# Attention of an audio tower on one core: the units of a step dealt to its three passes in another way

## The chip, the cores and the metric

One core of a Trainium2 chip runs the whole program. The metric is device time in microseconds, the median of several executions. TensorE's clock has two levels, 2.4 and 1.2 GHz; the profile lists which share of full speed was granted.

## What is computed

The reference, cut to what matters (B=16 items, T=750 tokens, D=128, H=8 heads, E=8 experts):

```python
# 1: embedding of time differences, smoothed forward and backward (alpha 0.1), then linear
x_smooth = (ewma(x_emb) + flip(ewma(flip(x_emb)))) * 0.5
h = x_smooth @ W_lin.T + b_lin
# 2: retention with decay per head, gated
x = layernorm(h)
q, k, v = x @ wq.T + bq, x @ wk.T + bk, x @ wv.T + bv
scores = einsum('bihd,bjhd->bhij', q, k) / sqrt(DH) * decay    # decay where j >= i
out = einsum('bhij,bjhd->bihd', scores, v)
h = h + silu(x @ wg.T + bg) * out
# 3: experts choose tokens (softmax over tokens, top 1024), two layers with gelu, added back
h = h + ffn(layernorm(h))
```

## The kernel before

Stage 1 (everything up to the rows that the experts take) runs over the 16 items as a pipeline of steps n = -1 to 17; stage 2 (threshold search, gather, experts) follows behind a barrier. Only stage 1 is touched.

An item's 750 tokens are six chunks of 125, worked off in three batches of two chunks, last chunks first. In step n the item n ("own") goes through its batches, item n+1 ("after") gets its queries, keys, values and gate, item n-1 ("before") its output rows, and item n-2 ("last") its second layer norm. Each engine has its own written-out order (`step` in the engine's block), in three passes divided by blank lines; pass one begins with scores of batch 1 of the own item, pass two with batch 2, pass three with batch 0 of the next.

The units on TensorE: `scores` (16 matmuls into ps_score, L417), `values` (the state's part L435, then prob times v, L445), `feature_units` of one half of the tokens (q and k, L485), `token_units` and the last tokens (k and v by token, L490), gate (L508), `state_unit` (L520), `output_units` (L530, L536), and in some steps `norm_units`, `variance_unit`, `spread_units` for the next block of four items. Units other than scores take turns on four PSUM banks: `unit_order` lists them in TensorE's order, `claim` makes each wait until the unit four places ahead has been read out. `values` of batch 0 waits for the state (`state_done`).

After a scores unit, ScalarE copies the upper heads' half to prob (`copy_scores`, L625) and GpSimd multiplies that half by the decay mask in place (`mask_high`, L721); VectorE multiplies the lower half from PSUM (`mask_low`, L845). The next scores unit waits for both reads. ScalarE also copies features, tokens (`values_out`, L656), gates, output rows (`rows`) and logits; VectorE makes keys (L881), states (products L865, scan L872), gated outputs (`gated_out`, L858), the second norm's statistics and `finish_rows` (L906, L908); GpSimd also has `decay_gate` (L746), `first_rstd` (L732) and `second_rstd` (L740). Every four items the smoothing (`smooth_diff` L785, scans L792 and L796, `smooth_sum` L802) and the first norm of the next block are spread over steps: smoothing at n = 2 and 6, norm products at -1, 3, 7, variances at 0, 4, 8, powers at 1, 5, 9, spread of the deviations at 2, 6, 10. SyncE's queue loads the items (`load`, e_in and r_in) and stores the rows from two row buffers.

## Time and profile before

| | us |
|---|---|
| median of 3 executions | 655.21 (653.1 to 656.19) |
| the profiled execution | 656.03, span 654.2 |
| stage 1 in it | up to 345.5 |
| first scores of items 0, 1 and 15 | 49.73, 67.26, 316.17 |

Busy time over the span: TensorE 535.9 us (82%), VectorE 400.9 (61%), ScalarE 285.8 (44%), GpSimd 354.5 (54%). Every view is of one profiled execution. In the timeline a row holds the start, the time from the first start to the last end of a group of equal instructions, the engine, the source line, what it writes and reads, and in brackets the engine's idle time ahead of it with what ended it. In the view by stretch a row holds start and end of the stretch, its length, each engine's busy time with its instructions, and the mean granted clock (PEclk, 1.00 is 2.4 GHz).

### The profile page before, as it was taken

To read this page: it belongs to the slowest core of one execution; us is meant where nothing else is said; L and a number is where in the kernel's file an instruction comes from. 1 tells how busy PE (TensorE), PEld (TensorE's weight loads), DVE (VectorE), ACT (ScalarE), POOL (GpSimd) and SP (SyncE) were. 2 spreads that over 40 slices of the span, in tenths; PEclk is the share of its full clock that TensorE was granted. 3 is DMA by queue.
4 is the path that set the end of the run, shared out by engine and by line. 5 is a ranking of instruction groups with operands and counts; after the bars stand their busy time and mean duration, and the time that the engine had idled before them with its cause. 6 is when DMAs were issued, how large, how long until landed. Compare 5 with 4: busy or idle time off the path is not lost. (4 is left out here: it accounts for less than half of the span.)

```text
span 654.2 us, 15115 instructions
## 1 busy us (share of the span) xinstructions
PE 535.9 (82%) x6275; PEld 369.9 (57%) x6275; DVE 400.9 (61%) x813; ACT 285.8 (44%) x614; POOL 354.5 (54%) x242
## 2 busy tenths in 40 slices
PE   5998989999899989999947886269798788798580
PEld 2545666676566666666735554246675664674450
DVE  6206468756786576666746887946777777662110
ACT  1045554545555465555413453025354536446430
POOL 8305554557665485555530000424678878878855
PEclk9999987988899899999985998557797797897795
DMA  6030012212132223222124000001444443434322
GB/s 232 8 77 1 3 49 56 77 45 75 49 82 68 74 63 80 75 75 58 52 74 123 2 0 2 13 23 39 58 83 59 63 87 41 81 81 40 46 25 24
DMA packets 45144, 37.05 MB, mean 57 GB/s; under 512 B 5842, under 2 KB 39186, under 8 KB 44948
## 3 DMA queue, kind: packets, MB, share of 16 engines
q1 hardware_dynamic: 33236, 25.82, 14.8%
q0 software_dynamic: 11264, 8.72, 10.4%
q10 hardware_dynamic: 576, 1.54, 0.6%
q8 instruction: 50, 0.82, 0.5%
q14 instruction: 18, 0.15, 0.1%
HBM read 12.86 MB, written 16.96 MB: 46 GB/s over the span
## 5 line engine op out<-in xcount | busy, mean ns | idle before, releaser
L721 POOL TENSOR_TENSOR prob<-prob,cst 125x1000 f32<-125x1000 f32 x48 | 102.4, 2133 | 107.9 <-ACT prob L625 107.9
L1323 POOL DMA_INDIRECT taken<-rows_dram,idx x64 | 66.1, 1033 | 110.5 <-DVE idx L1504 91.6
L1343 POOL DMA_INDIRECT out<-y,idx_add x64 | 100.9, 1576 | 29.8 <-issue 18.6
L625 ACT COPY prob<-ps_score 125x1000 f32<-125x1000 f32 x48 | 47.6, 993 | 102.3 <-PE ps_score L417 102.3
L1228 PE MATMUL bank<-takenT,w_sb 128*128 128x512 f32 x128 | 77.0, 737 | 8.5 <-issue 8.1
L1491 DVE TENSOR_TENSOR slot_hot<-numbers,bank 125x4096 bf16<-125x4096 bf16 x18 | 78.9, 4413 | 0.0
L845 DVE TENSOR_TENSOR prob<-ps_score,cst 125x1000 f32<-125x1000 f32 x48 | 57.5, 1198 | 33.2 <-PE ps_score L417 33.1
L1237 PEld LDWEIGHTS bank<-w_sb,hidden 128*128 128x128 f32 x512 | 58.4, 192 | 3.8 <-issue 3.8
L417 PE MATMUL ps_score<-q_pair,k_feat 32*125 32x250 f32 x768 | 58.5, 420 | 1.1 <-DVE prob L845 1.1
L1237 PE MATMUL bank<-w_sb,hidden 128*128 128x128 f32 x512 | 58.5, 275 | 0.0
L445 PE MATMUL bank<-prob,v_split 125*32 125x125 f32 x1536 | 56.6, 292 | 0.4 <-POOL prob L721 0.4
L1228 PEld LDWEIGHTS bank<-takenT,w_sb 128*128 128x128 f32 x128 | 25.9, 231 | 42.7 <-issue 24.9
L858 DVE TENSOR_TENSOR attn<-bank,gate 128x250 f32<-128x250 f32 x48 | 19.9, 415 | 47.8 <-PE bank L445 47.7
L1304 ACT ACTIVATE hidden<-bank,b_sb 128x512 f32<-128x512 f32 x64 | 43.1, 687 | 13.2 <-PE bank L1228 13.1
L1193 PE MATMUL bank<-block_val,slot_hot 125*128 125x16 bf16 x768 | 28.1, 179 | 24.5 <-DVE slot_hot L1491 24.5
L445 PEld LDWEIGHTS bank<-prob,v_split 125*32 125x32 f32 x1536 | 42.3, 117 | 10.3 <-issue 9.8
L1541 DVE TENSOR_TENSOR y_sum<-bank,b_sb 128x512 f32<-128x512 f32 (+1 forms) x17 | 11.2, 660 | 58.7 <-PE bank L1237 58.7
L1273 ACT ACTIVATE takenN<-taken 128x128 f32<-128x128 f32 x64 | 26.1, 482 | 45.4 <-DMA taken<-rows_dram,idx 45.4
L417 PEld LDWEIGHTS ps_score<-q_pair,k_feat 32*125 32x125 f32 x768 | 36.8, 197 | 14.4 <-issue 11.1
L746 POOL TENSOR_TENSOR gate<-gate,cst 128x750 f32<-128x750 f32 x16 | 27.5, 1719 | 30.0 <-ACT gate L642 30.0
L1193 PEld LDWEIGHTS bank<-block_val,slot_hot 125*128 125x128 bf16 x768 | 27.4, 118 | 25.8 <-DVE slot_hot L1491 22.0
L435 PE MATMUL bank<-q,state 32*32 32x125 f32 x640 | 29.9, 295 | 12.4 <-ACT q L616 12.4
(178 smaller groups left out, 972.1 us busy)
## 6 DMA issues: line engine op xcount, KB each, us to landing
rows_dram<-row_sb SPq DMA_DIRECT2D x16, 404.3 KB
out<-row_sb SPq DMA_DIRECT2D x16, 375.0 KB
w_sb<-in_L_ffn_W SPq DMA_DIRECT2D x16, 256.0 KB
r_in<-smooth SPq DMA_DIRECT2D x32, 93.8 KB, 3.5
e_in<-s_norm SPq DMA_DIRECT2D x32, 93.8 KB, 2.1
cst<-in_consts SPq DMA_DIRECT2D x1, 1674.5 KB
xin<-in_x ACTq DMA_DIRECT2D x4, 375.0 KB, 7.6
taken<-rows_dram,idx POOLq DMA_INDIRECT x64
```

The source lines that it names most:

```text
L417: m = pe.matmul(ps_score[0:C, g, t * 2 * C:(t + 1) * 2 * C], k_feat[it % 2][rows, mine], q_pair[it % 2][rows, :, mine], start=True, stop=T ...
L445: m = pe.matmul(out[rows, t * C:(t + 1) * C], v_split[it % 2][:, first_of(b) + t, e * D + 32 * g:e * D + 32 * g + 32], prob[no % 2][:, g, ...
L625: act.copy(prob[no % 2][:, 2:4, :, :, :].rearrange("p g t e i -> p g (t e i)"), ps_score[0:C, 2:4, 0:BATCH * 2 * C]).then_inc(high_copied, 1)
L721: pool.tensor_tensor(high, high, const("mask", C).rearrange("p (g i) -> p g i", g=4)[:, 2:4, :].unsqueeze(2) .broadcast_to([C, 2, BATCH, 2 ...
L845: dve.tensor_tensor(prob[no % 2][:, 0:2, :, :, :].rearrange("p g t e i -> p g t (e i)"), ps_score[0:C, 0:2, 0:BATCH * 2 * C].rearrange("p ...
L1193: m = pe.matmul(ps_idx[:, 0:2 * G], slot_hot[it.slot][:, t // RUN, :, t % RUN], block_val[it.slot][:, t // RUN, :, t % RUN], start=(t == 0 ...
L1228: pe.matmul(ps_H[u % 2][:, :], w1_sb[it.slot][:, f * 128:(f + 1) * 128], takenT[:, k * 512:(k + 1) * 512], start=True, stop=True).then_inc ...
L1237: m = pe.matmul(ps[:, (g - lo) * D:(g - lo + 1) * D], hidden[:, f, g * 128:(g + 1) * 128], w2_sb[it.slot][:, f, :], start=(f == 0), stop=( ...
L1304: act.activation(hidden[:, f, k * 512:(k + 1) * 512], ps_H[u % 2][:, :], ACT.Gelu, bias=b1_sb[it.slot][:, f:f + 1]).then_inc(hidden_done, 1)
L1323: pool.indirect_dma_start(out=taken[it.slot][:, g, :], out_offset=None, in_=rows_dram[:, :], in_offset=bass.IndirectOffsetOnAxis(ap=idx[it ...
L1343: pool.indirect_dma_start(out=out_rows[:, :], out_offset=bass.IndirectOffsetOnAxis(ap=idx_add[it.slot][:, g:g + 1], axis=0), in_=y[it.slot ...
L1491: dve.tensor_tensor(slot_hot[it.slot][:, runs, :, :], slot_nos.broadcast_to([C, n, 128, RUN]), slots[:, runs].broadcast_to([C, n, 128, RUN ...
```

## The change

TensorE's pass one gets the state unit of the own item (it stood in pass three of the step before), the gate (now one matmul group on each of two row groups) and the second half of the features; pass two keeps two of three token units and gets the first half of the features; pass three gets the last token unit. The spread of deviations goes from pass one to behind the second-pass values. The bank order follows. On VectorE states come first in the step, the keys of pass two come ahead of mask_low, the third key product and the second norm move a pass, and the smoothing's two scans are done in two steps (forward at n = 2 and 6, backward and sum at 3 and 7). On ScalarE and GpSimd the counterparts move likewise; `second_rstd` stands behind `decay_gate`, `keep_logits` behind `rows`. There are three row buffers. The counts of instructions stay.

```diff
+ROW_BUFFERS = 3
@@ unit_order
+        if own:
+            order += [("s", n)]
         if after:
-            order += [("q0", n + 1), ("k0", n + 1), ("q1", n + 1), ("k1", n + 1)]
-        if n in SPREAD_AT:
-            order += [("r0", SPREAD_AT[n]), ("r1", SPREAD_AT[n])]
+            order += [("g0", n + 1), ("g1", n + 1), ("q1", n + 1), ("k1", n + 1)]
         if own:
             order += [("a0", n)]
         if after:
-            order += [("u0", n + 1), ("u1", n + 1), ("u2", n + 1), ("g0", n + 1), ("g1", n + 1)]
+            order += [("u0", n + 1), ("u1", n + 1)]
         if n in VARIANCE_AT:
             order += [("w", VARIANCE_AT[n])]
+        if after:
+            order += [("q0", n + 1), ("k0", n + 1)]
         if own:
             order += [("a1", n)]
+        if n in SPREAD_AT:
+            order += [("r0", SPREAD_AT[n]), ("r1", SPREAD_AT[n])]
         if after:
-            order += [("s", n + 1)]
+            order += [("u2", n + 1)]
@@ TensorE: scores, values
-                if b == 0:
-                    pe.wait_ge(read["k1"], it + 1)
+                if b < 2:
+                    pe.wait_ge(read[f"k{1 - b}"], it + 1)
...
                     pe.wait_ge(state_done, it + 1)
-                    for k in range(3):
-                        pe.wait_ge(read[f"u{k}"], it + 1)
@@ TensorE: the gate by itself
+            def gate_units(it):
+                slot = it % PER_BLOCK
+                pe.wait_ge(e_loaded[slot], (it // PER_BLOCK + 1) * 64)
+                for k, at in enumerate((0, 64)):
+                    pe.matmul(claim(f"g{k}", it)[:, 0:HALF * C], w_raw[at:at + CH + 2, 3, :],
+                              e_in[slot][at:at + CH + 2, half_of(k)], start=True, stop=True).then_inc(filled[f"g{k}"], 1)
@@ TensorE: step
                     scores(own, 1)
+                    state_unit(own)
                 if after is not None:
-                    feature_units(after, 0)
+                    gate_units(after)
                     feature_units(after, 1)
-                if n in SPREAD_AT:
-                    spread_units(SPREAD_AT[n])
                 if own is not None:
                     values(own, 0)
...
                     token_units(after)
-                    last_tokens_and_gate(after)
                 if n in VARIANCE_AT:
                     variance_unit(VARIANCE_AT[n])
+                if after is not None:
+                    feature_units(after, 0)
                 if own is not None:
                     values(own, 1)
+                if n in SPREAD_AT:
+                    spread_units(SPREAD_AT[n])
...
                     scores(after, 0)
-                    state_unit(after)
+                    last_token_unit(after)
@@ ScalarE: step
-                    features(after, 0)
+                    gates(after)
                     features(after, 1)
-                if n in SPREAD_AT:
-                    keep_rstd(SPREAD_AT[n])
...
                     values_out(after, 0)
                     values_out(after, 1)
-                    values_out(after, 2)
-                    gates(after)
+                    features(after, 0)
+                if n in SPREAD_AT:
+                    keep_rstd(SPREAD_AT[n])
 
                 if after is not None:
                     copy_scores(after, 0)
-                if last is not None:
-                    keep_logits(last)
+                    values_out(after, 2)
                 if before is not None:
                     rows(before, 0)
                     rows(before, 1)
+                if last is not None:
+                    keep_logits(last)
@@ GpSimd: step
-                if last is not None:
-                    second_rstd(last)
...
                     decay_gate(after)
+                if last is not None:
+                    second_rstd(last)
@@ VectorE: step, as it stands after
                if own is not None:
                    states(own)
                    mask_low(own, 1)
                if normed_now and normed_now > 1:
                    smooth_backward(normed_now)
                if own is not None:
                    gated_out(own, 0)

                if after is not None:
                    keys(after, 0)
                    keys(after, 1)
                if own is not None:
                    mask_low(own, 2)
                if n in SPREAD_AT:
                    spread_rstd(SPREAD_AT[n])
                if n in VARIANCE_AT:
                    variances(VARIANCE_AT[n])
                if last is not None:
                    norm_stats(last, 0)
                    norm_stats(last, 1)
                    norm_moments(last)
                if own is not None:
                    gated_out(own, 1)
                if n in SPREAD_AT:
                    norm_rows(SPREAD_AT[n])

                if after is not None:
                    mask_low(after, 0)
                if normed_now and normed_now > 1:
                    smooth_sum(normed_now)
                if after is not None:
                    keys(after, 2)
                if normed_now:
                    norm_products(normed_now)
                if j:
                    smooth_diff(j)
                    smooth_forward(j)
                if last is not None:
                    finish_rows(last)
                if own is not None:
                    gated_out(own, 2)
```

## Rows read from the trace of the kernel before

**Rows 1.** The page: granted clock in 40 equal slices of the span, in tenths.
```profile
PEclk9999987988899899999985998557797797897795
```
**Rows 2.** View by stretch: start, steps, all fourteen, from second scores to second scores.
```profile
49.73:70.66 20.93, 19.23 (x322) 12.81 (x321) 13.08 (x19) 9.24 (x20) 9.09 (x6) 0.92 0.01 2
...
87.30:110.49 23.19, 21.39 (x283) 14.70 (x279) 16.77 (x33) 10.36 (x24) 10.72 (x6) 0.71 0.21 53
...
165.03:184.45 19.42, 17.36 (x282) 12.21 (x278) 16.39 (x33) 10.23 (x24) 11.52 (x6) 0.91 0.22 55
...
238.94:256.85 17.91, 15.86 (x282) 11.27 (x278) 12.73 (x29) 10.13 (x24) 9.95 (x6) 1.00 0.27 68
...
273.09:289.32 16.23, 15.03 (x277) 10.65 (x273) 11.26 (x26) 9.39 (x22) 9.39 (x5) 1.00 0.29 75
...
70.66:321.79 251.13, 231.72 (x3863) 163.78 (x3859) 172.67 (x375) 133.90 (x313) 148.19 (x79) 0.94 0.24 62
```
**Rows 3.** Timeline of a plain step (pass three of step 11, then step 12).
```profile
267.47 1.13 PE L417 MATMUL ps_score<-q_pair,k_feat 32*125 32x250 f32 x16
...
268.53 0.56 PE L520 MATMUL bank<-v_split,k_tok 125*32 125x32 f32 x40
...
269.02 0.96 PE L530 MATMUL bank<-h_w,r_in 33*125 33x136 f32 x12
...
269.74 2.13 POOL L721 TENSOR_TENSOR prob<-prob,cst 125x1000 f32<-125x1000 f32 x1 [1.51 <-ACT prob L625]
269.78 0.32 DVE L865 TENSOR_TENSOR products<-bank,cst 128x160 f32<-128x160 f32 x1
...
270.13 2.08 DVE L872 TENSOR_TENSOR_SCAN state<-cst,products 128x160 f32<-128x160 f32 x1
...
273.22 0.42 DVE L858 TENSOR_TENSOR attn<-bank,gate 128x250 f32<-128x250 f32 x1 [1.01 <-PE bank L445]
...
274.14 1.53 PE L485 MATMUL bank<-e_in,w_raw 34*128 34x375 f32 x8
...
276.63 0.44 PE L435 MATMUL bank<-q,state 32*32 32x125 f32 x8 [0.95 <-ACT q L616]
...
278.00 1.13 PE L417 MATMUL ps_score<-q_pair,k_feat 32*125 32x250 f32 x16
...
282.12 0.66 PE L435 MATMUL bank<-q,state 32*32 32x125 f32 x16
...
283.70 0.49 PE L417 MATMUL ps_score<-q_pair,k_feat 32*125 32x250 f32 x4
```
**Rows 4.** Timeline: VectorE and GpSimd side by side; last the power's line (min/median/max ns).
```profile
181.10 2.13 POOL L721 TENSOR_TENSOR prob<-prob,cst 125x1000 f32<-125x1000 f32 x1 [0.57 <-ACT prob L625]
...
182.38 1.20 DVE L872 TENSOR_TENSOR_SCAN state<-cst,products 128x160 f32<-128x160 f32 x1
...
101.09 1.71 DVE L792 TENSOR_TENSOR_SCAN fwd<-keep,diff 128x750 f32<-128x750 f32 x1
...
91.64 0.93 DVE L785 TENSOR_TENSOR diff<-xin 128x749 f32<-128x749 f32 x1
91.80 1.95 POOL L740 TENSOR_TENSOR row_sb<-moments,cst 125x6 f32<-125x6 f32 x1
...
L740 POOL TENSOR_TENSOR row_sb<-moments,cst x16: 1326/1327/1947, 91.8 to 339.1; 125x6 f32<-125x6 f32 x16
```
**Rows 5.** Timeline: token units in the first step, and the wait behind them.
```profile
43.11 1.34 PE L490 MATMUL bank<-w_raw,e_in 34*125 34x256 f32 x9
...
45.27 0.90 PE L508 MATMUL bank<-e_in,w_raw 34*128 34x375 f32 x2 [0.17 <-ACT v_split L656]
```
**Rows 6.** Timeline: the last item's third scores unit.
```profile
324.23 1.13 PE L417 MATMUL ps_score<-q_pair,k_feat 32*125 32x250 f32 x16
```
**Rows 7.** View by stretch: two stretches of the same length behind spread units.
```profile
170.25:173.66 3.41, 3.41 (x52) 2.46 (x56) 1.38 (x4) 1.17 (x3) 1.23 (x1) 0.50 0.12 28
...
241.93:245.34 3.41, 2.02 (x46) 1.63 (x46) 2.29 (x12) 3.29 (x9) 2.74 (x2) 1.00 0.34 94
```

More of the change, by code:

```diff
@@ L200, in program @@
         logits = sb("logits", [C, NC, B * E])
-        row_sb = [sb(f"row_sb{k}", [C, NC, ROW]) for k in range(2)]
+        row_sb = [sb(f"row_sb{k}", [C, NC, ROW]) for k in range(ROW_BUFFERS)]
         stage1 = ExitStack()
@@ L287, in program @@
         logits_kept = sem("logits_kept")
-        h2_out = [sem(f"h2_out{k}") for k in range(2)]
-        rows_out = [sem(f"rows_out{k}") for k in range(2)]
+        h2_out = [sem(f"h2_out{k}") for k in range(ROW_BUFFERS)]
+        rows_out = [sem(f"rows_out{k}") for k in range(ROW_BUFFERS)]
         block = nc.Block()
@@ L348, in step @@
                 if last is not None:
-                    slot = last % 2
+                    slot = last % ROW_BUFFERS
                     sp.wait_ge(row_done, last + 1)
@@ L353, in step @@
                 if before is not None:
-                    slot = before % 2
+                    slot = before % ROW_BUFFERS
                     sp.wait_ge(read["o1"], before + 1)
@@ L610, in features @@
                 act.wait_ge(filled[f"q{k}"], it + 1)
-                if k == 0 and it >= 2:
+                if k == 1 and it >= 2:
                     act.wait_ge(valued, batch_no(it - 1, 0))
@@ L903, in finish_rows @@
             def finish_rows(it):
-                row = row_sb[it % 2]
+                row = row_sb[it % ROW_BUFFERS]
                 dve.wait_ge(rstd2_done, it + 1)
@@ L933, in step @@
                 if own is not None:
+                    states(own)
                     mask_low(own, 1)
+                if normed_now and normed_now > 1:
+                    smooth_backward(normed_now)
+                if own is not None:
+                    gated_out(own, 0)
+                if after is not None:
+                    keys(after, 0)
+                    keys(after, 1)
+                if own is not None:
+                    mask_low(own, 2)
+                if n in SPREAD_AT:
+                    spread_rstd(SPREAD_AT[n])
+                if n in VARIANCE_AT:
+                    variances(VARIANCE_AT[n])
                 if last is not None:
@@ L938, in step @@
                     norm_moments(last)
+                if own is not None:
+                    gated_out(own, 1)
+                if n in SPREAD_AT:
+                    norm_rows(SPREAD_AT[n])
+                if after is not None:
+                    mask_low(after, 0)
+                if normed_now and normed_now > 1:
+                    smooth_sum(normed_now)
+                if after is not None:
+                    keys(after, 2)
+                if normed_now:
+                    norm_products(normed_now)
                 if j:
                     smooth_diff(j)
-                if n in SPREAD_AT:
-                    norm_rows(SPREAD_AT[n])
-                if own is not None:
-                    gated_out(own, 0)
-                if own is not None:
-                    mask_low(own, 2)
-                if after is not None:
-                    for k in range(3):
-                        keys(after, k)
-                if n in VARIANCE_AT:
-                    variances(VARIANCE_AT[n])
-                if j:
                     smooth_forward(j)
@@ L957, in step @@
                 if own is not None:
-                    gated_out(own, 1)
-                if after is not None:
-                    mask_low(after, 0)
-                    states(after)
-                if n in NORM_AT:
-                    norm_products(NORM_AT[n])
-                if j:
-                    smooth_backward(j)
-                if own is not None:
                     gated_out(own, 2)
-                if j:
-                    smooth_sum(j)
-                if n in POWER_AT:
-                    spread_rstd(POWER_AT[n])
             all_steps(step)
@@ L1325, in take @@
                         in_offset=bass.IndirectOffsetOnAxis(ap=idx[it.slot][:, g:g + 1], axis=0)).then_inc(taken_in[it.slot][g // 4], 16)
-            for k in range(2):
-                pool.wait_ge(rows_out[k], 16 * B // 2)
-                pool.wait_ge(h2_out[k], 16 * B // 2)
+            for k in range(ROW_BUFFERS):
+                pool.wait_ge(rows_out[k], len(range(k, B, ROW_BUFFERS)) * 16)
+                pool.wait_ge(h2_out[k], len(range(k, B, ROW_BUFFERS)) * 16)
             take(item(0))
```

34 lines of the change are left out of this document (15 added, 19 removed).

## The prediction

> **What bounds the kernel now.** I read the page's clock line first [rows 1]: it shows slices under full speed inside the first half, where TensorE has work all the time. The change touches only that half (attention, up to 345.6 us). Then I cut the attention into its steps with the view of busy time by stretch, from one step's second scores unit to the next one's [rows 2]. A plain step, with nothing of the smoothing in it, takes 16.23 us with TensorE busy for 15.03 of them; the fourteen steps 1 to 14 take 251.13. So 251.13 - 14 x 16.23 = 23.9 us are extra, in the steps that also spread, smooth, normalise or take variances. Part of it is half clock: a mean of 0.94 over 251.13 us means some 30 us at the lower of its two levels (1.2 instead of 2.4 GHz). Its price: steps 2 and 6 do the same work; they have 13.4 and 3.5 us of half clock and take 23.19 and 19.42, so 3.77 us for 9.9: 0.38 per us, some 11 us in all.
>
> The timeline of the plain step 12 [rows 3] gives the units' prices as start to start: scores 1.06 (267.47 to 268.53), the state unit 0.49 (the outputs start at 269.02; its own row is 0.56 long), eight feature matmuls 1.53, so half of them 0.77 or a little less; a values unit 1.58 in passes two and three (282.12 to 283.70), 1.38 in pass one (276.63 to 278.00). Two waits stand in the step: 0.95 for ScalarE's copy of q ahead of the first values, and the one inside the tokens and gates. By passes, cut at 267.47, 273.09, 278.00 and 283.70, the step is 4.91 (first) + 5.70 (second) + 5.62 (third).
>
> **The state scan's price.** The scan (line 872) is 2.08 us long in the row, and the change puts it on TensorE's path: state unit, products, scan, first values. Read so, the change is worth nothing. But the scan is not that long. It starts 0.39 after GpSimd's mask multiply and ends 0.34 after the multiply's end (269.74 + 2.13 = 271.87; 270.13 + 2.08 = 272.21). Where it started late in a multiply it took 1.20 and again ended 0.35 after it [rows 4]; the other fourteen scans end so too. Its own time is about 0.36, which also follows from the 750-column scan (1.71 x 160/750 = 0.365). It waits for GpSimd to finish. The reverse is there too: a diff of two SBUF tensors started 0.16 before GpSimd's power and took 0.93, as the other one does, and the power took 1.95 where its median is 1.33. Whoever starts first keeps the other out for a whole instruction.
>
> **Pass one after the change**, from the start of scores(n,1): state unit at 1.06, its end at 1.62, products at about 1.68, scan at 1.68 + 0.35 = 2.03 (products to scan as in rows 3). GpSimd's multiply of that scores unit can start at 269.74 - 267.47 = 2.27. So the scan is ahead by 0.24 us, ends at about 2.39, and the multiply waits 0.1. Gates (the shape of features, now on two row groups at once) run from 1.55 to 2.3, half the features to 3.05; ScalarE has copied the first gate out by then, which frees the bank of the first values. Values start at about 3.05, not held by the scan, and end at 4.43 (4.91 before).
> **Pass two**: scores 1.06, tokens, features, then values once the token bank is copied out: 2.16 after the tokens' start, as in the first step, where VectorE and ScalarE were free [rows 5]. 1.06 + 2.16 + 1.58 = 4.80 (5.70). VectorE now does the keys ahead of mask_low, which makes that mask some 1.8 us later; it still ends about 0.6 before the next scores want it.
> **Pass three** loses the state unit (0.49) and gains the last token unit, four matmuls on one row group, one after another: about 0.96 (nine of them, two abreast, are 1.34 long with the tail [rows 5], 0.22 a pair). 5.62 - 0.49 + 0.96 = 6.09.
> Step: 15.32 against 16.23, so -0.91, and 14 x 0.91 = **-12.7 us**.
>
> Moved waits and what queues behind them: finish_rows (two SBUF inputs, so it waits for a multiply) ends about 0.7 before VectorE must take gated_out and states of the next step; keep_logits behind it on ScalarE ends before the next score copy; second_rstd goes behind decay_gate on GpSimd, which is busy for 9.39 of a plain step's 16.23 us [rows 2]. On SP the load of a block's first item waits for the rows of deviations about a pass longer; its four transfers land about when the gates want them, and some lateness would be seen as a wait of the gates. All this at nothing, with 0.7 as the least cover; without it each tenth is a tenth a step, and past 1.4 the scan loses its place (first rival). The mask behind keys and the third row buffer cost nothing in the loop: no row of a middle step shows ScalarE waiting for a buffer, so nothing is won either.
>
> **Steps with more in them**, after: *spread* (2, 6, 10): transposes now follow the second-pass values, and the outputs wait for ScalarE's copy of the deviations, behind norm_stats and gated_out: about 0.8 + 0.9 = 1.7; alone it cost 17.91 - 16.23 = 1.68 before [rows 2], so no gain. *Smoothing* (2, 6): diff (0.93) and the forward scan (1.71) stand in pass three ahead of finish_rows, gated_out and the next states, and each waits for GpSimd; the next states then come about 1.2 late and lose their place to the multiply: I take 2.7 at steps 3 and 7, and with TensorE idle that long one fall of the clock each, 3.4 us at 0.38 = 1.3. *Norm* (3, 7): smooth_sum (as long as diff, 0.93) stands ahead of keys and waits for the multiply (up to 2.13); the norm units wait for it: 1.5 of work and 1.6 of waiting, 3.1. *Variance* (4, 8): 0.9, since the token wait now runs beside it, and 0.2 for a chance of the clock. Sum 3 x 1.7 + 2 x 4.0 + 2 x 3.1 + 2 x 1.1 = 21.5 against 23.9: **-2.4**. Bounds: 14 (no clock falls, VectorE wins the port) and 32 (as much half clock as now).
>
> **Both ends.** The first step (20.93) has 3.3 us of half clock and a gate wait which paired gates shorten; the scan there probably waits: -2 (bounds -4, +1). At the last item no features hide the scan: 2.44 before (321.79 to 324.23 [rows 6]), 2.39 + 0.06 + 1.38 = 3.83 after: +1.4. The third buffer lets the last rows be copied earlier, but SP's last transfers follow each other: 0 (bounds -2, +0.5).
> Sum -12.7 - 2.4 - 2.0 + 1.4 = -15.7. The profiled execution took 656.03 (span 654.2), 0.8 above the median 655.21: 640.3, against the median 639.5. **Forecast 640.**
>
> **Clock.** In plain steps, with their wait of 0.95 us, the clock stayed at 2.4 GHz [rows 2]; it fell behind stretches in which TensorE waited or had only transposes or four-column matmuls. Right behind the spread of step 6 it is at 1.2 GHz, behind that of step 10 at 2.4 [rows 7]. The Trainium skill (TensorE: Matmul & The Clock Gate, "Part 4: PE-mode transpose") says that transposes don't count as busy for the clock. That speaks against spread units wherever they stand; the trace has it both ways. By it each of the three would be followed by a fall, 3 x 1.3 = 3.9 us more than the forecast, 644.
>
> **Rivals.**
> *The scan comes second (slower).* The 0.24 us is the whole case. If GpSimd has the port first (VectorE late by a quarter of a us, or the multiply early), the scan ends at 2.27 + 2.13 + 0.34 = 4.74, values start at 4.80 and pass one is 6.18: +1.75 a step, 14 x 1.75 = 24.5, 664.5, and with waits of 2 us in each step perhaps some half clock: 666. It decides where VectorE's products begin later than 1.92 after the scores. For it: all sixteen scans of now wait. Against: now mask_low stands before them; after, only gated_out stands there, which ends about 0.55 after the scores' start (0.13 + 0.42 [rows 3]). Chance 0.17. The Trainium skill (SBUF — State Buffer, "Who interferes with whom") says that the issue order alone decides, and that a VectorE instruction with two SBUF inputs waits for a GpSimd one that reads SBUF; the rows agree with both orders, so the margin is all that counts.
> *The scan needs its 2.08 by itself* (the change doesn't do what it says): values at 2.03 + 2.08 + 0.06 = 4.17, pass one 5.55, 14 x 1.12 = 15.7 more: 656. Against: the 1.20 row. Chance 0.07.
> *The loaded steps eat more*: waits in spread, smooth and norm steps with as much half clock as now: 32 instead of 21.5, 650.5; with half of that, 647. Chance 0.11.
> *They eat less* (no fall, VectorE first at the port): 14: 632. Chance 0.08.
> The forecast has the remaining 0.57.
>
> **Numbers.** The range leaves out the first rival and the outer part of the others: 631 to 656, which holds about 0.8. A measurement of this kernel can tell about 0.5% (3.3 us) from no change: faster (below 651.9) 0.57 + 0.11 + 0.08 = 0.76; within it 0.07; slower 0.17.
>
> **What would show it.** Right: in plain steps after, the scan is about 0.36 to 0.4 long and starts before the multiply; a step is 15.3; the first values wait for ScalarE's gate copy and the second for v_split, none for the scan; the granted clock is 1.0 in plain steps. Smoothing shows as waits of 2 to 3 us at the values of steps 3 and 7 and 1.5 at their norm units. Wrong: scans of about 2.4 or more, ending 0.34 behind a multiply, steps of 17; or half clock in plain steps; or steps of 15.3 with a stage end that is no earlier, then the loaded steps took it.

## The result, and the profile after

Device time fell from 654.21 us (median of 4, 653.1 to 656.19) to **625.75 us** (median of 4, 622.94 to 633.04), a ratio of 0.9547 with the 95% interval 0.9478 to 0.9616. The ratio leaves out the slow execution of 633.04 us and a fifth, likewise slow, of 634.30. The forecast was 640 within 631 to 656: right in direction, too slow by 14 us, and the time lies below the range. Below, "Measured" gives the median of the whole kernel's time, with the lowest and highest in brackets; times of steps are of one profiled execution. The profiled execution took 628.47 us (span 626.7).

Where the 27.5 us between the two spans (654.2 and 626.7) lie, cut at the same points as in the prediction:

| part | forecast | measured |
|---|---|---|
| up to the second scores of step 1 (70.66 to 62.46) | -2.0 | -8.2 |
| steps 1 to 14, plain price: 14 x (15.30 - 16.23) | -12.7 | -13.0 |
| steps 1 to 14, what the loaded steps add (23.9 to 11.3) | -2.4 | -12.6 |
| last item (2.44 to 4.03) | +1.4 | +1.6 |
| from there to the start of the second half | 0 | +0.7 |
| second half (code unchanged) | 0 | +4.0 |

The page's row of the granted clock, which answers to [rows 1], is at 9 in nearly every slice of the first half:
```profile
PEclk9999999899999999999755895559889889697795
```
The view by stretch cuts the changed kernel as [rows 2] cuts the one before (columns: stretch, its length, busy time of PE, PEld, DVE, ACT and POOL, granted clock, DMA share, GB/s): the first step, then steps 2, 3, 4, 8, 10 and the plain step 12, and last all fourteen.
```profile
44.87:62.46 17.59, 17.59 (x286) 11.84 (x285) 9.75 (x18) 9.89 (x22) 9.50 (x5) 1.00 0.01 2
...
77.76:94.43 16.67, 15.89 (x282) 11.36 (x278) 12.57 (x30) 10.20 (x23) 10.77 (x6) 1.00 0.19 48
94.43:111.30 16.87, 16.74 (x280) 11.80 (x276) 14.65 (x33) 9.44 (x23) 10.09 (x6) 1.00 0.28 73
111.30:129.22 17.92, 17.92 (x289) 13.18 (x285) 10.36 (x27) 9.60 (x22) 9.38 (x5) 0.90 0.26 71
...
178.05:194.41 16.36, 16.36 (x289) 12.11 (x285) 10.27 (x27) 9.60 (x22) 9.39 (x5) 1.00 0.30 79
...
209.71:226.46 16.75, 15.89 (x283) 11.37 (x279) 10.25 (x31) 10.48 (x25) 11.45 (x7) 1.00 0.28 72
...
241.76:257.06 15.30, 14.83 (x276) 10.81 (x273) 10.10 (x26) 9.50 (x22) 9.35 (x5) 1.00 0.30 80
...
62.46:287.95 225.49, 219.14 (x3862) 158.63 (x3858) 152.78 (x374) 135.17 (x313) 148.50 (x79) 0.99 0.26 68
```
The plain step is 15.30 (forecast 15.32), with TensorE idle for 0.47 us of it instead of 1.20. What the loaded steps add to the plain 15.30: step 2 has 1.37, step 3 1.57, step 10 1.45, step 8 1.06. Only step 4 shows a fall of the clock, to a mean of 0.90; the stretch at 1.2 GHz is 3.41 us long and costs 17.92 - 16.36 = 1.56 against step 8, which does the same work.

The timeline of that plain step answers to [rows 3]:
```profile
241.76 1.12 PE L422 MATMUL ps_score<-q_pair,k_feat 32*125 32x250 f32 x16
...
243.42 0.33 DVE L872 TENSOR_TENSOR products<-bank,cst 128x160 f32<-128x160 f32 x1 [1.10 <-PE bank L524]
...
243.78 0.49 DVE L879 TENSOR_TENSOR_SCAN state<-cst,products 128x160 f32<-128x160 f32 x1
244.02 2.18 POOL L728 TENSOR_TENSOR prob<-prob,cst 125x1000 f32<-125x1000 f32 x1 [3.56 <-ACT prob L631]
...
244.84 0.44 PE L438 MATMUL bank<-q,state 32*32 32x125 f32 x8
...
246.21 1.13 PE L422 MATMUL ps_score<-q_pair,k_feat 32*125 32x250 f32 x16
...
249.50 0.66 PE L438 MATMUL bank<-q,state 32*32 32x125 f32 x16 [0.47 <-ACT v_split L663]
...
251.08 1.13 PE L422 MATMUL ps_score<-q_pair,k_feat 32*125 32x250 f32 x16
```
The scan starts at 2.02 us after the scores (forecast 2.03), 0.24 ahead of the multiply (forecast 0.24), and takes 0.49 instead of 2.08; all sixteen scans do. The first values follow at 244.84 without a wait of TensorE, and the second wait 0.47 for v_split. By passes the step is 4.45 + 4.87 + 5.98; forecast were 4.43 + 4.80 + 6.09.

### The profile page after: what moved, and what is told of

Same layout as the page of the kernel before. It is cut to its first block and busy times, and to the rows that moved or that the text cites. A ratio compares the mean times of both kernels' runs of the same rounds, so it can differ in the third digit from the quotient of the medians.

```text
span 626.7 us, 15098 instructions
## 1 busy us (share of the span) xinstructions
PE 521.9 (83%) x6275; PEld 367.3 (59%) x6275; DVE 376.4 (60%) x813; ACT 287.4 (46%) x614; POOL 355.6 (57%) x242
## 5 line engine op out<-in xcount | busy, mean ns | idle before, releaser
L728 POOL TENSOR_TENSOR prob<-prob,cst 125x1000 f32<-125x1000 f32 x48 | 106.1, 2210 | 93.2 <-ACT prob L631 93.2
L422 PE MATMUL ps_score<-q_pair,k_feat 32*125 32x250 f32 x768 | 54.8, 398 | 0.0
L448 PE MATMUL bank<-prob,v_split 125*32 125x125 f32 x1536 | 52.1, 276 | 0.0
L448 PEld LDWEIGHTS bank<-prob,v_split 125*32 125x32 f32 x1536 | 39.2, 111 | 8.3 <-issue 8.0
L422 PEld LDWEIGHTS ps_score<-q_pair,k_feat 32*125 32x125 f32 x768 | 34.5, 183 | 11.4 <-issue 10.3
L888 DVE TENSOR_TENSOR k_tok<-bank,cst 125x256 f32<-125x256 f32 x48 | 18.7, 418 | 36.2 <-PE bank L491 36.2
L1150 PE MATMUL bank<-cst 128*128 128x256 f32 x96 | 39.9, 538 | 0.0
```

Source lines behind the costliest of these rows:

```text
L422: m = pe.matmul(ps_score[0:C, g, t * 2 * C:(t + 1) * 2 * C], k_feat[it % 2][rows, mine], q_pair[it % 2][rows, :, mine], start=True, stop=T ...
L448: m = pe.matmul(out[rows, t * C:(t + 1) * C], v_split[it % 2][:, first_of(b) + t, e * D + 32 * g:e * D + 32 * g + 32], prob[no % 2][:, g, ...
L728: pool.tensor_tensor(high, high, const("mask", C).rearrange("p (g i) -> p g i", g=4)[:, 2:4, :].unsqueeze(2) .broadcast_to([C, 2, BATCH, 2 ...
L1150: pe.matmul(banks[7][:, 0:256], const("centre"), const("projections")[:, 0:256], start=True, stop=True)
```

## The experiments

### Is the scan's place worth what was said?

*The changed kernel with VectorE's mask product back ahead of the state's products and scan*:
```
-                    states(own)
                     mask_low(own, 1)
+                    states(own)
```


> The changed kernel with only this undone: in the first pass VectorE takes its mask product ahead of the state's products and scan, so that the scan starts after GpSimd's mask multiply has begun. Theory: the scan's row is about 2 us in all 14 steps, ends 0.34 us after the multiply and so some 2.2 us later than in the changed kernel; values of pass one begin about 1.8 us later; plain step 15.30 + 1.8 = 17.1 us, which is longer than the 16.23 of before; 14 x 1.8 = 25 us, and more where TensorE's clock falls on top; whole time 651 us or above (1.04 of the changed kernel). Rival (the order on VectorE is of no account, the state's scan being hidden behind gates and features): plain step 15.3 to 15.6, whole time within 1% of the changed kernel.

Measured: 683.74 us (676.99 to 697.89), 1.038 of the kernel before (1.029 to 1.046). The profiled execution is the longest of the four, 697.89. The timeline of a plain step, and in the view by stretch that step and all fourteen:
```profile
338.12 1.13 PE L422 MATMUL ps_score<-q_pair,k_feat 32*125 32x250 f32 x16
...
340.38 2.13 POOL L728 TENSOR_TENSOR prob<-prob,cst 125x1000 f32<-125x1000 f32 x1 [3.55 <-ACT prob L631]
...
340.78 2.08 DVE L879 TENSOR_TENSOR_SCAN state<-cst,products 128x160 f32<-128x160 f32 x1
...
343.01 0.44 PE L438 MATMUL bank<-q,state 32*32 32x125 f32 x8 [1.31 <-DVE state L879]
```
```profile
338.12:355.23 17.11, 15.33 (x276) 11.07 (x273) 11.70 (x26) 9.49 (x22) 9.30 (x5) 1.00 0.18 49
74.56:355.23 280.67, 254.82 (x3862) 179.88 (x3859) 176.58 (x374) 135.35 (x313) 147.10 (x79) 0.88 0.21 54
```
The scan starts 0.40 after the multiply, ends 0.35 behind it, and the first values now wait 1.31 for it. The plain step is 17.11 where 17.1 was expected: 14 x 1.81 = 25.3 us. But the fourteen steps of this execution grew by 280.67 - 225.49 = 55.2. Most of the rest goes with the clock: 0.88 over 280.67 us is 2 x 0.12 x 280.67 = 67 us at 1.2 GHz. Beside 14 x 17.11 = 239.5 stand 41.1 us of extras, 31 more than the 9.7 that the changed kernel has without its one fall: 0.47 per us at half clock, if all 31 are the clock's. By the medians the whole kernel lost 683.74 - 625.75 = 58.0, which is 33 more than the plain steps' 25.3, so the long execution alone does not make the difference. So the first rival's mechanism and place were right, and its price too low by half: it had some 2 us for the clock. The waits alone do not bring the clock down: steps 5, 12, 13 and 14 have the same wait and stand at 1.00.

*The kernel before with its products and scan ahead of its mask product in the third pass* (two lines exchanged):


> The kernel before with only this: in the third pass VectorE runs the state's products and scan ahead of its mask product, so that the scan starts before GpSimd's mask multiply. Theory (the scan's 2.08 us are a wait for GpSimd, and in the kernel before that wait is off TensorE's path): the scan's row falls from 2.08 to about 0.49 us, and a plain step stays at 16.23 us within 0.15; the whole time stays within 0.5% of before. Rival (the wait of the scan itself costs the kernel before its 0.93 us a step): plain step 15.3 to 15.5, whole time 0.98 of before. Rival of the work term (the scan needs its 2.08 us): its row stays at 2 us.

Measured: 655.01 us, 1.0063 of before (0.9995 to 1.0132). The scan is short here too, as the row of its line shows (min/median/max ns), and the plain steps stay at 16.23:
```profile
L872 DVE TENSOR_TENSOR_SCAN state<-cst,products x16: 490/492/2299, 52.1 to 317.4; 128x160 f32<-128x160 f32 x16
```
So the scan's long row cost the kernel before nothing. The change does not gain by making the scan short; it can put the scan on TensorE's path because it is short there.

### The start

*Both kernels once more, unchanged.*


> The kernel before, unchanged, once more, for its start. In the two profiled executions the first scores unit starts at 49.73 us before and at 44.87 after, though the instructions ahead of it are the same but for the first gates and features; TensorE's setup products are already shorter after (2.4 instead of 1.2 GHz from about 14.8 us on instead of 23.5). Theory (the setup's clock differs from execution to execution, not with the change): here or in the next run the first scores unit starts at another time than in the first profile of the same kernel, by 2 to 5 us, and the attention's steps 1 to 14 take 251 within 3 us. Rival (the changed first features and gates bring the 4.9 us): 49.7 within 0.5 us again.

> The changed kernel, unchanged, once more. Theory of the setup clock: first scores unit at another time than 44.87 us by up to 5 us, while plain steps are 15.30 us within 0.05 and steps 1 to 14 take 225.5 within 3 us; whole time 0.955 of before within 0.01. Rival: first scores unit at 44.9 within 0.5 us.

Measured: 653.41 us, and 625.58 us (ratio 0.951, 0.9436 to 0.9584). The first scores unit came at 50.10 and 45.42, so neither run alone decided. The runs of the changed kernel's variants did, since their setup is the same code. The timeline of the setup's twelve small products, in the changed kernel, in its second profile, and in the variant with the late power (below):
```profile
15.44 1.47 PE L468 MATMUL bank<-cst,prod 128*125 128x4 f32 x12
```
```profile
15.74 1.73 PE L468 MATMUL bank<-cst,prod 128*125 128x4 f32 x12
```
```profile
16.03 2.68 PE L468 MATMUL bank<-cst,prod 128*125 128x4 f32 x12
```
The same products take 1.47 and 1.73 us in two executions and 2.68 in the third. In eleven profiles of kernels with the changed kernel's setup the first scores unit comes early in eight (44.77 to 45.42, the products at 1.47 to 1.73) and late in three (48.66 to 48.85, the products at 2.68); in the six profiles of kernels with the start of before it comes late (49.70 to 50.12). So some 3.8 of the 8.2 us at the start is not the change's first gates and features. Late with late, the second scores of step 1 come at 67.80 and 67.98 instead of 70.66: -2.7 to -2.9, against a forecast of -2. Whether the kernel before can have the short start is open: none of the six showed it. If both kinds of kernel had it equally often, six late of six beside three of eleven would be rare (by these counts, under 1 in 100), so a part of the change in it is not ruled out.

### Why steps 3 and 7 cost so little

Forecast were 4.0 us of smoothing and 3.1 of norm for each of the two blocks. The timeline of steps 2 and 3 of the changed kernel, VectorE, GpSimd and ScalarE in step 2 and at the start of step 3, then VectorE and GpSimd in pass three of step 3:
```profile
91.53 0.93 DVE L792 TENSOR_TENSOR diff<-xin 128x749 f32<-128x749 f32 x1
...
92.56 3.48 DVE L799 TENSOR_TENSOR_SCAN fwd<-keep,diff 128x750 f32<-128x750 f32 x1
...
96.81 0.49 DVE L879 TENSOR_TENSOR_SCAN state<-cst,products 128x160 f32<-128x160 f32 x1
...
91.65 2.81 POOL L728 TENSOR_TENSOR prob<-prob,cst 125x1000 f32<-125x1000 f32 x1 [1.30 <-ACT prob L631]
97.45 2.14 POOL L728 TENSOR_TENSOR prob<-prob,cst 125x1000 f32<-125x1000 f32 x1 [2.99 <-ACT prob L631]
...
96.25 0.23 ACT L677 COPY logits<-row_sb 125x48 f32<-125x48 f32 x1 [2.79 <-DVE row_sb L915]
96.39 0.99 ACT L631 COPY prob<-ps_score 125x1000 f32<-125x1000 f32 x1
...
106.59 0.93 DVE L809 TENSOR_TENSOR smooth<-fwd,bwd 128x750 f32<-128x750 f32 x1
...
106.62 2.89 POOL L728 TENSOR_TENSOR prob<-prob,cst 125x1000 f32<-125x1000 f32 x1
```
Three close races go VectorE's way. The diff starts 0.12 ahead of the multiply, the sum 0.03 ahead. The forward scan does lose (3.48 long instead of 1.71) and the state's scan comes 0.36 later after its scores than in a plain step (96.81 - 94.43 = 2.38, against 2.02). It still keeps its place, because the copy of the logits (L677), which waits for the same finished rows, holds back ScalarE's scores copy, and the multiply with it. Five variants follow. Each undoes or moves one part, the one with two row buffers two.

*The power of the second variances behind the third pass's multiply* (two lines exchanged on GpSimd):


> The changed kernel with only this moved: on GpSimd the power of an item's second variances goes behind the third pass's mask multiply instead of ahead of it. Theory (in steps 3 and 7 the sum of the two scans got ahead of the multiply by 0.03 us, since GpSimd was still busy with that power): now the multiply starts as soon as ScalarE has copied the scores, the sum in steps 3 and 7 starts inside it and its row grows from 0.93 to about 2 us, the norm units behind it come later, and steps 3 and 7 are 18.3 to 18.9 instead of 16.8 us, 3 to 4 us in all, and more with a fall of TensorE's clock; the other steps stay as they are within 0.1 (the diff of steps 2 and 6 is ahead of the multiply by ScalarE's copies of the deviations, not by the power). Rival (the norm steps are cheap since the sum's wait would be hidden anyway): the sum's row grows, steps 3 and 7 stay at 16.8 within 0.3.

Measured: 631.14 us (0.963 of before). Steps 3 and 7 take 19.34 and 19.27 (+2.5 each; 18.3 to 18.9 was expected), and the clock does not fall in any of the fourteen, so that step 4 is 1.56 shorter (16.36); the others are as they were. The sum starts 0.28 behind the multiply and the norm units wait:
```profile
113.10 2.13 POOL L728 TENSOR_TENSOR prob<-prob,cst 125x1000 f32<-125x1000 f32 x1 [1.13 <-ACT prob L631]
...
113.38 2.65 DVE L809 TENSOR_TENSOR smooth<-fwd,bwd 128x750 f32<-128x750 f32 x1
...
116.08 1.70 PE L460 MATMUL bank<-smooth,a_blk 128*128 128x375 f32 x4 [0.78 <-DVE smooth L809]
```
*The copy of the logits in the next step's first pass*, off the scores copy's way:


> The changed kernel with only this moved: ScalarE's copy of the logits goes from the end of a step to the first pass of the next one, behind the copies of the features and ahead of the second scores copy, where ScalarE is idle for 0.6 us. Theory (at the start of steps 3 and 7 the state's scan is 0.4 us late behind the forward scan of the smoothing, and yet keeps its place, because the copy of the logits, which waits for the same finished rows, holds the copy of the scores back by as much, and GpSimd's multiply with it): without that the multiply starts 2.27 us after the scores as in a plain step, 0.1 us ahead of the scan; the scan at items 3 and 7 takes about 2 us instead of 0.49, values of the first pass start some 1.8 us later, and steps 3 and 7 are 18.4 to 18.7 instead of 16.8 us, 3.5 us in all, more with a fall of the clock. Plain steps stay at 15.30. Rival (the lateness has no one waiting for it, smoothing is simply off the path): all steps as in the changed kernel within 0.1.

Measured: 644.69 us (634.48 to 651.16; the profiled execution 639.22). Step 3 takes 19.95 and step 7 24.71, both with half clock; the clock is 0.96 over the fourteen steps. At step 3 the multiply is 0.11 ahead of the state's scan, as expected:
```profile
96.93 2.36 DVE L881 TENSOR_TENSOR_SCAN state<-cst,products 128x160 f32<-128x160 f32 x1
...
96.82 2.12 POOL L730 TENSOR_TENSOR prob<-prob,cst 125x1000 f32<-125x1000 f32 x1 [2.24 <-ACT prob L631]
...
99.44 0.45 PE L438 MATMUL bank<-q,state 32*32 32x125 f32 x8 [1.59 <-DVE state L881]
```
*Two row buffers instead of three*, which also puts the copy of the logits back ahead of the next rows:


> The changed kernel with two row buffers instead of three, and so with ScalarE's copy of the logits ahead of the copies of the next rows, as in the kernel before. Theory: plain steps stay at 15.30 us (ScalarE has over 1 us free at the end of a step); at the ends of steps 2 and 6 the logits wait for the forward scan, the two row copies (0.96 us) then follow them, and the next scores copy comes 0.9 to 1.0 us later, so that steps 3 and 7 grow by up to 1.0 us; the stretch from the last item's second scores unit to the first transfer of the second half stays at 25.9 us within 2. Whole time +0.5 to +3 us. Rival (the third buffer is what shortened the loaded steps): over +6 us, plain steps longer than 15.4.

Measured: 631.62 us (0.967 of before). Plain steps 15.30; steps 3 and 7 19.48 and 19.39, +2.6 each where up to 1.0 was expected. The expectation saw the scores copy only. ScalarE waits 4.17 for the finished rows before it copies the logits, the row copies follow, and TensorE's gates at the start of step 3 and its values at the end wait for these to free their banks:
```profile
101.59 0.23 ACT L677 COPY logits<-row_sb 125x48 f32<-125x48 f32 x1 [4.17 <-DVE row_sb L915]
...
102.37 0.89 PE L499 MATMUL bank<-e_in,w_raw 34*128 34x375 f32 x3 [0.97 <-ACT row_sb L640]
...
117.67 0.55 PE L438 MATMUL bank<-q,state 32*32 32x125 f32 x12 [1.56 <-ACT row_sb L640]
```
So it is the order of ScalarE's copies that costs here. Two row buffers with the logits last were not run, so what the third buffer alone is worth is not shown. Again no step has a fall of the clock.

*The mask product ahead of the two key products in pass two again*:


> The changed kernel with only this undone: in pass two VectorE takes its mask product ahead of the two key products again. Theory: the mask then runs while VectorE would wait for the tokens, the keys start within 0.1 us of where they did, and nothing on TensorE's path moves: all steps within 0.1 us, plain 15.30, whole time within 0.5%. Rival (the order is needed to free the token banks in time): plain step 15.5 or longer.

Measured: 637.16 us (0.984 of before), where no change was expected. Plain steps are 15.31, as expected. But at step 3 the backward scan keeps VectorE into pass two; with the mask first, the keys start 8.06 us after the step's second scores (102.96 - 94.90) instead of 7.04 (101.47 - 94.43), the values wait for the tokens, and the sum loses its place to the multiply:
```profile
103.94 1.06 PE L438 MATMUL bank<-q,state 32*32 32x125 f32 x16 [1.06 <-ACT v_split L663]
...
109.28 2.88 DVE L809 TENSOR_TENSOR smooth<-fwd,bwd 128x750 f32<-128x750 f32 x1
```
Steps 3 and 7 take 20.53 and 22.68, the clock is 0.96 over the fourteen.

*Backward scan and sum in the step of the forward scan again*:


> The changed kernel with only this undone: the smoothing's backward scan and the sum run in the same step as the forward scan again (steps 2 and 6, at the end of VectorE's step), not in the next. Theory: they stand ahead of the next step's state products, which come some 3 us later, behind the multiply too; steps 3 and 7 grow from 16.8 to 19.3 to 20.3 us, 5 to 7 us in all, and 1.3 to 1.5 us more for each fall of TensorE's clock. Plain steps stay at 15.30. Rival (VectorE has room for the scans wherever they stand, the loaded steps are shorter only because the clock stays up): steps 3 and 7 within 0.4 us of 16.8.

Measured: 650.53 us (639.96 to 651.31; the profiled execution 650.08). Steps 3 and 7 take 23.71 and 22.73, 6.8 and 5.9 more, above the expected 3 and one fall of the clock. TensorE waits twice in step 3, and its clock falls in steps 3, 7 and 8, beside the fall in step 4 that the changed kernel has too:
```profile
98.67 0.90 PE L486 MATMUL bank<-e_in,w_raw 34*128 34x375 f32 x2 [1.38 <-DVE attn L865]
101.31 1.61 PE L486 MATMUL bank<-e_in,w_raw 34*128 34x375 f32 x2 [1.75 <-DVE products L872]
```

### What keeps the clock up

*The changed kernel with the spread ahead of the first-pass values again* (transposes, copies and products in pass one):


> The changed kernel with only this undone: the spread of the deviations stands ahead of the first-pass values again (TensorE's transposes, ScalarE's copies and VectorE's products in pass one, its broadcast copy at the end of the step before). Theory: the spread alone, step 10, costs 1.7 to 2.2 us there instead of 1.45; in steps 2 and 6 ScalarE's copies no longer hold the third pass's scores copy back, so that the diff starts inside the multiply and its row grows from 0.93 to over 2 us; the next states come 0.2 to 0.4 us later, but the copy of the logits holds the scores copy as well, so steps 3 and 7 grow by at most 0.5. Whole time +1.5 to +3.5 us. Rival (transposes in the middle of the pass are what let TensorE's clock fall in the kernel before): falls of 3.4 us or more come back in steps 2, 6 and 10 and the loop grows by over 6 us.

Measured: 629.29 us (0.971 of before). The fourteen steps take 226.05 (+0.6): steps 2, 6 and 10 are 0.3 to 0.4 longer, steps 3 and 7 0.2 to 0.3 shorter. No fall came back. So the transposes' place does not decide the clock in the changed kernel. At items 6 and 10 the scan lost its place in this variant, and it cost little, for the transposes now stand between the features and the values and cover most of the wait:
```profile
212.40 2.15 DVE L879 TENSOR_TENSOR_SCAN state<-cst,products 128x160 f32<-128x160 f32 x1
...
214.69 0.44 PE L438 MATMUL bank<-q,state 32*32 32x125 f32 x8 [0.59 <-DVE state L879]
```

*The kernel before with one part, the other, and both*:


> The kernel before with only this of the change: the smoothing's backward scan and sum run one step after the forward scan (steps 3 and 7), the backward scan in pass one, the sum at the end of pass two. Theory S (the smoothing's waits at the end of step 2 cause the long stretch at half clock): step 2 falls from 23.2 to 20.5 us or less and has under 7 us of half clock, steps 1 to 14 take 246 us or less (251.1 and 248.2 in two executions of the kernel before). Theory P (the fall comes from pass one of step 2, where diff and the spread's products stand ahead of the gated values, and the scans at its end do not matter): step 2 stays at 22.5 to 23.5 us with about 13.7 us at half clock; steps 1 to 14 change by less than 2 us, up or down.

> The kernel before with only this of the change: the spread of the deviations stands behind the second-pass values (transposes, ScalarE's copies, VectorE's products, and the broadcast copy in pass two of the same step). Theory P: the fall to half clock in pass one of step 2 is gone or under 7 us, step 2 takes 19.5 to 20.5 instead of 23.2 us, step 10 (spread alone) stays at 17.5 to 18.0; steps 1 to 14 take 244 to 248 us. Theory S: step 2 stays at 22.5 us or more with over 10 us at half clock.

> The kernel before with both: spread behind the second-pass values, scans over two steps, everything else as before. If the two are what kept TensorE's clock up in the changed kernel (forecast: 21.5 us of extras in the loaded steps, measured 11.3): the extras of steps 1 to 14 over 14 x 16.23 us fall from 23.9 to 12 to 15 us, half clock in the loop from 30.7 to under 10 us, whole time 0.98 to 0.985 of before. If the clock stays up only because plain steps wait less (TensorE idle 0.47 instead of 1.20 us of a step): extras of 19 us or more, over 17 us at half clock, whole time within 1% of before.

| kernel | steps 2, 3, 7 | steps 1 to 14 | clock there | median time, ratio to before |
|---|---|---|---|---|
| before | 23.19, 17.50, 17.50 | 251.13 | 0.94 | 654.63 |
| scans over two steps | 23.23, 21.04, 22.37 | 258.02 | 0.93 | 661.99, ratio 1.020 (1.001 to 1.039) |
| spread late | 18.48, 19.56, 21.12 | 248.85 | 0.95 | 656.81, ratio 0.992 (0.979 to 1.006) |
| both | 18.49, 19.51, 21.23 | 248.90 | 0.96 | 656.23, ratio 1.010 (0.988 to 1.032) |

In the view by stretch, step 2 with the spread late, against 23.19 at 0.71 in [rows 2]:
```profile
87.32:105.80 18.48, 15.89 (x282) 11.31 (x279) 17.07 (x33) 10.22 (x24) 12.20 (x6) 1.00 0.17 44
```
Theory P was right on step 2: the long stretch at half clock there goes with the spread in pass one, and the scans at its end have no part in it. Its other numbers were missed: step 10 takes 18.57 with a fall of the clock (17.5 to 18.0 expected), the fourteen steps 248.85 (244 to 248). What step 2 gives, steps 3 and 7 mostly take, and with both parts together the extras are 248.90 - 14 x 16.23 = 21.7 us, about as in the two profiles of the kernel before (23.9 and 21.0). The last expectation's second case holds. The whole times say little here: in the profiles of the last two kernels the second half, unchanged, took 319.5 us against 308.7 in that of before. What the changed kernel has beside these two parts is the shorter wait in each step and the moves undone above. In steps 3 and 7 of the changed kernel the clock stays up; which of these would be enough for that is not shown, nor that it is the waits that decide it.

### The end of the first half

*Output transfers of the last two items from ScalarE's queue; then also the last row transfer from GpSimd's*:


> The changed kernel with the output transfers of the last two items issued from ScalarE's queue instead of SP's. At the end of the first half all compute engines are done at 306.8 us and wait until 313.85 for SP, whose last three issues take 2.67, 3.29 and 4.39 us one after another. Theory (an issue is long because its own queue is full, and another queue has its own room): SP's last issue ends about 309 us, the second half starts 4 to 5 us earlier (21 to 22 us after the last item's second scores unit instead of 25.9), whole time 0.993 of the changed kernel. Rival (the transfers themselves, some 105 GB/s there, are the limit, whichever queue they come from): the second half starts within 1 us of where it did.

> The changed kernel with the output transfers of the last two items on ScalarE's queue and the last item's row transfer on GpSimd's. With ScalarE's queue alone the second half started 22.5 us after the last item's second scores unit instead of 25.9, and SP's last issue still took 3.34 us. Theory (each queue has its own room): no issue ends after 308 us or so, the second half starts 19 to 20 us after the last item's second scores unit, and the whole time falls by 5 to 7 us (0.99 of the changed kernel). Rival (GpSimd's issue is slow, or the transfers share one limit): the second half starts at 22 us or later.

Timelines: SP's last issues and VectorE's first instruction of the second half in the changed kernel, then that first instruction with two queues, and with three:
```profile
302.91 2.67 SPq L356 DMA_DIRECT2D rows_dram<-row_sb  x1
305.63 3.29 SPq L361 DMA_DIRECT2D out<-row_sb  x1
308.96 4.39 SPq L356 DMA_DIRECT2D rows_dram<-row_sb  x1
...
313.93 0.06 DVE L1364 MEMSET passed<- 128x3 f32 x1 [7.40 <-PEq L984]
```
```profile
311.00 0.06 DVE L1369 MEMSET passed<- 128x3 f32 x1 [3.94 <-PEq L989]
```
```profile
319.71 0.06 DVE L1376 MEMSET passed<- 128x3 f32 x1 [13.21 <-PEq L995]
```
VectorE is done at 306.5 and idle for 7.40 us until SP has issued. A second queue halves that (3.94): the second half starts 22.5 us after the last item's second scores unit, where 21 to 22 was expected and 25.9 stood. SP's issue ahead of its last one takes 0.26 us, where the transfer of the same rows took 2.67 behind the output transfers. So an issue is long behind what its own queue still has to move; that the queue is full is not seen directly. The whole time, 625.45 us (0.957 of before), shows no difference that can be measured. With GpSimd's queue the half ends 5.8 us later: its issue is 1.80 long and done at 308.6, yet the second half waits until 319.7, and the time is 631.08 (0.975 of before). The rival's number was right. The list of transfers (KB, us from issue to landing) has GpSimd's land 12.5 us after 306.83, at 319.3, just ahead of the second half:
```profile
rows_dram<-row_sb POOLq DMA_DIRECT2D x1, 404.3 KB, 12.5
```
So the wait ends when that transfer has landed. Whether it ends because of that was not tested.

## Why the prediction was right, and where it was wrong

The forecast's sum was -15.7, the profiles differ by -27.5. Of the 11.8 between them the loaded steps are 10.2 and the start 6.2; the second half, the ends and the plain steps take back 4.6.

**The scan and the plain step: right.** The waits stand where they were forecast, and margin, passes and step came within 0.11 us; the errors of the passes (+0.02, +0.07, -0.11) happen to cancel. Only the scan's own time is 0.49 where 0.36 was worked out from its ends. The Trainium skill (SBUF — State Buffer, "Who interferes with whom") gives the rule that was weighed there, a lock that the first to issue holds; scans of 0.49 and 2.08 on either side of a multiply's start agree with it.

**Loaded steps: the term that failed,** 21.5 against 11.3 (lower bound 14). Spread, 3 x 1.7, came to 1.37 + 1.44 + 1.45 = 4.3. Smoothing, 2 x 4.0, came to nothing: the step "the next states then come about 1.2 late and lose their place" is where it broke. They came 0.4 late and the multiply was late with them. Of this chain the prediction knew each piece (it has the copy of the logits behind the finished rows) but took lateness on one side of a race without asking whether the same cause delays the other side. Norm, 2 x 3.1, came to 1.57 + 1.49: "waits for the multiply" was wrong by 0.03 us, for GpSimd was still at the power which the change itself had put there. That is luck: with the power elsewhere the wait came, and 2.5 us a step with it. Variance, 2 x 1.1, came to 2.6 + 1.06, with the one fall of the clock.

**"At nothing" was wrong for the copy of the logits and the mask behind the keys.** Both are worth nothing in a plain step, as said, and through steps 3 and 7 5 us (the logits behind the rows, undone together with the third buffer) and 10 us. The prediction looked for a row of a middle step that waits; the steps that pay are the loaded ones.

**The clock** was forecast to fall at steps 3 and 7 and to cost 0.38 per us at half clock. It did not fall there. The waits weren't there either, but that this is the reason is not shown: with 2.5 us more in steps 3 and 7 (late power, two buffers) it did not fall. Its price was somewhat too low where it fell: 1.56 for 3.41 us (0.46) in step 4, 0.47 in the kernel with the late scan. The Trainium skill's rule that transposes do not count as busy (TensorE: Matmul & The Clock Gate, "Part 4: PE-mode transpose"), by which the forecast would have been 644, is not borne out in the changed kernel: steps 2, 6 and 10 are at 1.00, with the transposes in either place. In the kernel before with the spread late, steps 6 and 10 do have a fall (0.91), but it comes ahead of the transposes: in step 10 the state's part of the second values, from 245.06 on, already takes 0.93 us instead of 0.66, and the transposes start at 247.74.

**Start and ends.** The start's -2.0 was near the -2.7 to -2.9 of late against late; the other 5 us are the setup at its faster pace and a first step at 1.00 instead of 0.92; the setup's pace was no term of the prediction. The last item's +1.4 came as +1.6. The second half, unchanged, took 4.0 us longer in the profile; over the profiles here it takes 306.8 to 319.6, by and large the longer, the lower the clock is at its start: the mean over its first 54.5 us is 0.89 at 306.8, 0.85 at 308.7 (before), 0.68 at 312.8 (changed) and 0.50 at 319.6. It is luck which of these a profile has.

So the forecast's place among its own rivals was "they eat less", which had a chance of 0.08 and was priced at 632; it came lower still: the loaded steps at 11.3 where that rival had 14, and the start 6.2 under the forecast.

## What to carry to other kernels

Where two engines exclude each other for an instruction, ask of each lateness whether its cause also delays the other one, and look at the loaded steps, not at the plain one, before a move is priced at nothing. When waits of 1 to 2 us repeat, TensorE's clock can be the larger half of their price: beside 25 us in the plain steps, the kernel with the late scan lost another 33 by the medians, and stood some 67 us at half clock in its profile. And a part of a change is worth what the rest lets it be: the scans over two steps are worth some 14 us of the fourteen steps in the changed kernel (239.76 against 225.49), and gained nothing in the kernel before, alone or with the late spread.

## What was not expected of the hardware

- Steps 3 and 7 longer by 2.5 us each had no fall of the clock in two kernels (1.00 over 229 us), and 3.1 us longer or more came with falls in three others (0.96). The longer times contain what the falls themselves cost, so the size of the waits does not tell the two apart.
- Identical setup code ran the same twelve products in 1.47 to 1.73 us in some executions and in 2.68 in others, and with the second all that follows comes some 3.8 us later.
- A transfer issued on GpSimd's queue at the end of a block held the next block back for 11 us after its issue was done, until it had landed, where SP's held it for its issue's length.
